# One long store for fifteen rounds of rows, and the first chunk of keys in one load

## The diff under test

Before, every round wrote its 128 rows of 256 bytes from one tile, in a store of its own, and the tile was written again once that store had landed. After, the tile holds all 16 rounds; rounds 0 to 14 leave in one store, issued once round 14 has been scaled, in which each partition's fifteen rows lie side by side (3,840 bytes), and round 15 leaves in a second one. The first chunk of keys comes in one load of 25.6 KB per partition, where it came in four of 6.4 KB. Those who use this chunk waited for all four pieces before, and wait for the one load now.

```diff
@@ -27,7 +27,6 @@
 
     COLS = 4
 
-    KEY_PIECES = [(0, 25), (25, 50), (50, 75), (75, 100)]
     VALUE_PIECES = [(0, 24), (24, 40), (40, 50)]
 
     TURNS = [(0, 1), (1, 4), (4, 8), (8, 12), (12, 16)]
@@ -45,7 +44,7 @@
     values_v = values.rearrange("(q r) (o i) d -> r q o (i d)", r=ROUNDS, o=PARTS)
     mask_v = mask.rearrange("(q r) x -> q r x", r=ROUNDS)
     target_v = target.rearrange("(q r) d -> q r d", r=ROUNDS)
-    out_v = out.rearrange("(q r) d -> r q d", r=ROUNDS)
+    out_v = out.rearrange("(q r) d -> q r d", r=ROUNDS)
 
     ctx = ExitStack()
     with ctx:
@@ -74,7 +73,7 @@
         credit = sb("credit", [P, 4])
         crossed = sb("crossed", [P, 2, D])
         mixed = sb("mixed", [D, P])
-        out_sb = sb("out_sb", [P, D])
+        out_sb = sb("out_sb", [P, ROUNDS, D])
         target_sb = sb("target_sb", [P, ROUNDS, D])
         target_r = sb("target_r", [D, P])
         target_t = sb("target_t", [D, ROUNDS * P])
@@ -98,7 +97,6 @@
 
         keys_in = [sem(f"keys_in{c}") for c in range(CHUNKS)]
         values_in = [sem(f"values_in{t}") for t in range(RT)]
-        key_pieces_in = sem("key_pieces_in")
 
 
         rest_in = [sem(f"rest_in{n}") for n in range(1, len(VALUE_PIECES))]
@@ -150,9 +148,7 @@
                     for rest in rest_in:
                         sp.sem_inc(rest, 16)
 
-            for i0, i1 in KEY_PIECES:
-                sp.dma_start(key_sb[0][:, i0:i1, :].rearrange("p i d -> p (i d)"),
-                             keys_v[0, 0, :, i0 * D:i1 * D]).then_inc(key_pieces_in, 16)
+            load_keys(0, 0, True)
             load_keys(0, 1, True)
             sp.dma_start(mask_raw[:, :, :], mask_v).then_inc(mask_in, 16)
             sp.dma_start(wv_sb[:, :], w_value).then_inc(wv_in, 16)
@@ -222,7 +218,7 @@
                     own[:, :].unsqueeze(1).to_broadcast([P, LI, TB]), ALU.mult).then_inc(spread_ready[t], 1)
 
             def body(r, first, ahead):
-                pool.wait_ge(keys_in[0], 16 * (r + 1))
+                pool.wait_ge(keys_in[0], 16 * (r + 2))
                 multiply(r + 1, 0)
                 for t in range(RT):
 
@@ -231,7 +227,7 @@
                         multiply(r + 1, 1)
                     spread_weights(r, t, first)
 
-            pool.wait_ge(key_pieces_in, 16 * len(KEY_PIECES))
+            pool.wait_ge(keys_in[0], 16)
             multiply(0, 0)
             pool.wait_ge(keys_in[1], 16)
             multiply(0, 1)
@@ -288,13 +284,13 @@
                 nc.vector.tensor_reduce(out=shift[:, :], in_=scores[:, :], axis=AX.X, op=ALU.max,
                                         negate=True).then_inc(shift_ready, 1)
 
-            dve.wait_ge(key_pieces_in, 16 * len(KEY_PIECES))
+            dve.wait_ge(keys_in[0], 16)
             chunk(0, 0)
             dve.wait_ge(keys_in[1], 16)
             chunk(0, 1)
             softmax(0)
             with dve.Fori(1, ROUNDS) as r:
-                dve.wait_ge(keys_in[0], 16 * r)
+                dve.wait_ge(keys_in[0], 16 * (r + 1))
                 chunk(r, 0)
                 dve.wait_ge(keys_in[1], 16 * (r + 1))
                 chunk(r, 1)
@@ -371,15 +367,17 @@
                 act.wait_ge(picked, RT * (r + 1))
                 nc.scalar.copy(mixed[:, :], mixed_ps[0:D, 0:P]).then_inc(mixed_copied, 1)
 
-            def store_out(r, first):
+            def scale_out(r):
                 act.wait_ge(out_ready, r + 2)
                 act.wait_ge(recip_ready, r + 1)
-
-                if not first:
-                    act.wait_ge(out_stored, 16 * r)
-                nc.scalar.mul(out_sb[:, :], out_ps[:, 0:D], recip[:, 0:1]).then_inc(out_copied, 1)
-                act.wait_ge(out_copied, r + 3)
-                act.dma_start(out_v[r], out_sb[:, :]).then_inc(out_stored, 16)
+                rows = out_sb[:, r, :] if isinstance(r, int) else (
+                    out_sb[:, bass.ds(r, 1), :].rearrange("p r d -> p (r d)"))
+                nc.scalar.mul(rows, out_ps[:, 0:D], recip[:, 0:1]).then_inc(out_copied, 1)
+
+            def store_out(r0, r1):
+
+                act.wait_ge(out_copied, r1 + 2)
+                act.dma_start(out_v[:, r0:r1, :], out_sb[:, r0:r1, :]).then_inc(out_stored, 16)
 
             def raw_mask(r):
                 if isinstance(r, int):
@@ -401,7 +399,7 @@
 
                 if left and not last:
                     copy_weights(r + 1, False)
-                store_out(r, first)
+                scale_out(r)
                 if left == 2:
                     cast_mask(r + 2, raw_mask(r + 2), False)
 
@@ -430,8 +428,11 @@
 
             act.sem_inc(target_staged, 2)
             body(ROUNDS - 2, False, 1, last=True)
+
+            store_out(0, ROUNDS - 1)
             body(ROUNDS - 1, False, 0)
-            act.wait_ge(out_stored, 16 * ROUNDS)
+            store_out(ROUNDS - 1, ROUNDS)
+            act.wait_ge(out_stored, 32)
 
         @block.tensor
         def _(pe):
```

## The program it belongs to

```python
# B = 2048, L = 200, D = 64
q = target_key @ W_target.T
k = jnp.einsum('bld,ed->ble', item_keys, W_item)
v = jnp.einsum('bld,ed->ble', item_values, W_value)
scores = jnp.einsum('bd,bld->bl', q, k) / jnp.sqrt(D)
scores = scores + -1e8 * (1.0 - mask)
w = softmax(scores, axis=1)
out = jnp.einsum('bl,bld->bd', w, v)      # (2048, 64)
```

## Where the time went without the edit

| | us or share |
|---|---|
| Time, median of 3 runs | 507.64 (507.51 to 508.26) |
| The profiled execution's own time | 507.89 |
| Its span in the profile | 505.8 |
| VectorE (DVE) busy | 393.8, 78% |
| GpSimd (POOL) busy | 308.4, 61% |
| TensorE matmul (PE) busy | 238.9, 47% |
| ScalarE (ACT) busy | 79.8, 16% |
| HBM traffic over the span | 212.52 MB, 420 GB/s |

### Profiler output for the unedited kernel

The page is one execution under the profiler, slowest core; times in us unless marked ns, Lnnn a source line. Parts: engine busy times, 40 slices in busy tenths (PEclk is TensorE's granted clock), DMA queues, the critical chain, the costliest instruction groups (busy, mean ns, idle before and its releaser), DMA issues.

```text
span 505.8 us, 15504 instructions
## 1 busy us (share of the span) xinstructions
PE 238.9 (47%) x6751; PEld 212.1 (42%) x6751; DVE 393.8 (78%) x129; ACT 79.8 (16%) x295; POOL 308.4 (61%) x99
## 2 busy tenths in 40 slices
PE   2026354545735465145534355534355434455377
PEld 1015343544634465144533245433354433445366
DVE  1997898777887777998959778796878959779743
ACT  1031030302103021030212111021210212102021
POOL 1616777555776555957395573947739387483920
PEclk9999597666566666576766967678585675757597
DMA  8999999999999999999999999999999999999995
GB/s 347 416 431 426 429 434 430 428 421 429 431 441 423 423 427 423 415 408 434 435 436 422 422 429 431 439 427 426 421 432 432 434 426 419 433 427 440 417 425 219
DMA packets 17429, 212.52 MB, mean 420 GB/s; under 512 B 4080, under 2 KB 4240, under 8 KB 5264
## 3 DMA queue, kind: packets, MB, share of 16 engines
q1 hardware_dynamic: 14912, 211.77, 98.5%
q10 hardware_dynamic: 2512, 0.69, 0.6%
HBM read 211.93 MB, written 0.52 MB: 420 GB/s over the span
## 4 chain that ended last, share of the span: by engine, by line
DMA 48%; DVE 22%; issue 12%; PE 10%; POOL 4%; SPq 2%; ACT 1%; POOLq 0%; DVEq 0%
DMA key<-in_r_item_keys 24%; DMA value<-in_r_item_values 24%; DVE dots L279 15%; PE cross L495 7%; DVE key L274 7%; POOL key L210 4%; PE placed_ps L480 1%; PE mixed_ps L504 1%; SPq L147 1%; PE query L449 1%; SPq L136 0%; SPq L154 0%; ACT weights L361 0%; SPq L197 0%; ACT crossed L368 0%
## 5 line engine op out<-in xcount | busy, mean ns | idle before, releaser
L495 PE MATMUL cross<-value,spread 128*32 128x64 f32 x6400 | 164.3, 285 | 176.3 <-issue 74.5
L279 DVE TENSOR_REDUCE dots<-key 128x100 f32<-128x6400 f32 x32 | 218.2, 6820 | 18.1 <-POOL key L210 17.3
L495 PEld LDWEIGHTS cross<-value,spread 128*32 128x32 f32 x6400 | 152.7, 154 | 185.3 <-issue 164.6
L220 POOL TENSOR_TENSOR spread<-weights,own 128x1600 f32<-128x1600 f32 x60 | 171.7, 2884 | 74.2 <-ACT weights L361 74.2
L274 DVE TENSOR_TENSOR key<-key,query 128x4480 f32<-128x4480 f32 x32 | 154.3, 4821 | 75.7 <-DMA key<-in_r_item_keys 66.2
L210 POOL TENSOR_TENSOR key<-key,query_sb 128x1920 f32<-128x1920 f32 x32 | 136.4, 4263 | 100.0 <-DMA key<-in_r_item_keys 89.8
L368 ACT COPY crossed<-cross 128x64 f32<-128x64 f32 x64 | 13.1, 213 | 225.7 <-PE cross L495 225.5
L350 ACT ACTIVATE exps_sb<-scores,shift 32x200 f32<-32x200 f32 x64 | 29.4, 459 | 70.8 <-DVE recip L268 62.8
L480 PE MATMUL placed_ps<-exps_sb,place 128*128 128x200 f32 x128 | 32.6, 409 | 12.8 <-ACT exps_sb L350 9.3
L480 PEld LDWEIGHTS placed_ps<-exps_sb,place 128*128 128x128 f32 x128 | 26.9, 233 | 14.3 <-ACT exps_sb L350 9.5
L449 PE MATMUL query<-w_query,target_r 64*128 64x64 f32 x36 | 12.0, 434 | 40.8 <-DVE key L274 40.1
(11 more groups left out here) (32 smaller groups left out, 38.8 us busy)
## 6 DMA issues: line engine op xcount, KB each, us to landing
value<-in_r_item_values SPq DMA_DIRECT2D x63, 1600.0 KB, 21.8
key<-in_r_item_keys SPq DMA_DIRECT2D x31, 3200.0 KB, 17.1
key<-in_r_item_keys SPq DMA_DIRECT2D x4, 800.0 KB, 7.1
mask_raw<-in_r_mask SPq DMA_DIRECT2D x1, 1600.0 KB, 20.0
value<-in_r_item_values SPq DMA_DIRECT2D x1, 768.0 KB, 11.7
out<-out_sb ACTq DMA_DIRECT2D x16, 32.0 KB, 8.5
value<-in_r_item_values SPq DMA_DIRECT2D x1, 512.0 KB, 12.3
target_sb<-in_r_target_key SPq DMA_DIRECT2D x1, 384.0 KB, 19.9
```

What stands on the lines that cost most here:

```text
L220: nc.gpsimd.tensor_tensor(spread[:, t, :, :], weights[:, t, :].unsqueeze(2).to_broadcast([P, LI, TB]), own[:, :].unsqueeze(1).to_broadcast ...
L279: nc.vector.tensor_reduce(out=dots[:, c * CI:(c + 1) * CI], in_=key_sb[c][:, :, :], axis=AX.X, op=ALU.add).then_inc(summed, 1)
L495: last = nc.tensor.matmul(cross[t % 2][q:q + TB, 0:D], spread[:, t, i, :], value_sb[t][:, i * D:(i + 1) * D], start=(i < COLS), stop=(i >= ...
```

## On the chip

Slower: a run takes 0.64% more time than it did.

The kernel after takes 510.98 us (median of 6 runs, 510.93 to 511.51), the kernel before 507.58 us beside it. The ratio is 1.0064, with a 95% interval of 1.0051 to 1.0077: some 3.3 us slower. The profiled execution after took 511.39 us, its span is 509.3 us.

The account below looks back on a forecast made before the run. Loads were taken to bound the kernel, their queue holding the sixteen DMA engines for 98.5% of the span. 507.64 - 1.2 (stores) - 0.1 (fewer key pieces) + 3.5 (idle engines) = 509.8 us, range 505.9 to 513.0.

Parts of the forecast that it names:

- This chain: At the start: target's head lands late behind key pieces, VectorE starts late, next keys are asked late, engines idle; 3.5 us taken.
- The delay of target: Head of target, beside 25.6 KB key packets, lands at 13 to 15 us instead of 10; 3 to 5 us idle.
- 13 turns on each engine: Target's head and the two weights take some 13 turns, each small packet seeming to wait for one large, 0.8 to 1 us.
- The slack: Before the next keys are asked at 23.99 us: next to no slack, so no later slack returns the idle time.
- the dry point: About 10,000 KB asked before the next keys, some 24.4 us at 420 GB/s, so the engines run dry near 26.5 us.
- about 2 us from asking to first bytes: For the next key load: about 2 us between SyncE's asking and first bytes, leaving next to no slack.
- The stores: Some two thousand 256-byte pieces become 128 of 3,840 bytes: 1.2 us gained, while the bytes still move among the last loads.
- fewer pieces of keys: First chunk of keys in one load: fewer pieces may save another 0.1 us.

## Afterwards

### Why the prediction was right, and where three of its terms were off

**The time.** 509.8 us was forecast, with 505.9 to 513.0 as the range and slower as the likeliest side. The kernel went from 507.58 to 510.98 us.

**The main cause.** The first chunk of keys as one load, with 25.6 KB packets where there were 6.4 KB ones, makes the small load of target's first rounds, which ScalarE issues beside it, land 13.8 us after its issue, where it took 8.3. The query needs it, VectorE starts at 17.79 instead of 12.29 us, and SyncE may ask for the next keys at 29.49 instead of 23.99 us. By then all that had been asked has been delivered, and the sixteen DMA engines stand idle for some 3 us, from about 27.5 to 30.4 us, in a kernel that is bound by them. With the single load alone the kernel took 512.08 us against 508.21 and showed the same 3 us of idle engines; with both parts of the change, but the head of target issued ahead of the keys in their own queue, it took 508.35 us, level with before. This chain was the prediction's, and each link of it is in the trace.

**The delay of target was taken too small.** The prediction counted 13 turns on each engine, the packets of the two weights and of target's head, each of which waits for one packet of keys, 0.8 to 1 us long. It put the landing at 13 to 15 us, a delay of 3 to 5 us, and took 3.5. The delay was 5.5 us, and target was there at 15.6 us. The turns were as counted: in the kernel after, 208 small packets on 16 engines, 13 on each, start between 3.2 and 15.2 us, one for each of the 208 packets of the other queue. At about 1 us each they were at the upper end of the size taken, and none began before 3.2 us, which is what put the landing past 15 us. The length of a turn goes with the packets beside it: 0.28 us beside 6.4 KB packets, 0.52 us beside 12.8 KB ones, 1 us beside 25.6 KB ones. The Trainium skill, page "DMA: Bandwidth & Descriptors", section "Queues, rings and completion order", says that each DMA engine takes turns between its queues and changes only at packet boundaries; by that rule, the trace agrees, at all three lengths. What the profile counts as a packet was here one row of a load or the 4 bytes that signal its completion. Length is not the whole of it. With four loads of 25.6 KB packets target was there at 12.42 us, 2.3 us later than before and 3.2 us earlier than with the one load. There the first weight passed ahead of the keys, and every load adds 16 packets to the count, one per engine (14,528 packets in the queue of keys and values with these four loads, 14,480 with the one), so an estimate by turns is that some small packets meet a short signal instead of a large packet. How the 3.2 us divide, no run shows.

**The slack was not near zero.** The prediction put the dry point near 26.5 us, took about 2 us from asking to first bytes, and so left next to nothing. No run shows the 2 us: the late keys were asked at 29.49 us and their first packets started between 30.4 and 30.5, 1 us later. The engines ran dry near 27.5 us. So an estimate from these two is that asking may come as late as about 26.5 us, some 2.5 us later than before. Two runs bear it out: with four loads cut by partitions the next keys were asked at 26.30 us and the kernel took 508.55 us against 508.82 (ratio 0.9980 to 1.0008); with two pieces they were asked at 25.68 us and it took 508.85 against 508.82 (0.9987 to 1.0020). Some of the slack may not be free: in the first 100 us both kernels moved 0.4 MB less than the kernel before, 0.9 us at the full rate, which their times do not show. The two misses nearly cancel: 5.5 less 2.5 is 3.0 us of idle engines, where 3.5 was taken. That the term came out so near is luck.

**The stores gave nothing that the runs could see.** 1.2 us was taken for the cost of some two thousand 256-byte packets over that of their bytes, from the 3.0 us that the profile puts down to their queue. With the long store alone the kernel took 508.57 us against 508.21 (ratio 0.9995 to 1.0021), so at most 0.25 us was gained. The share of a queue is the time in which its packets were under way; from 60 to 480 us the core moves 427 GB/s with the 2,016 packets of the stores and without them, so no time of the engines came free beyond that of the bytes, and the bytes only move to the end. The Trainium skill, page "DMA: Bandwidth & Descriptors", section "Specifications", names 512 bytes as the least transfer for full rate; no run here shows a cost in time of the 256-byte rows in these stores. The 0.1 us taken for fewer pieces of keys is below what any run here resolves.

Without the stores' 1.2 us the sum would have been 511.0 us.

### What to carry to other kernels

A small load that the first compute waits for shares the engines with whatever bulk load stands in the other queue, packet by packet: count its packets per engine, and give each the time of one bulk packet. Put it ahead of the bulk in the same queue (2.3 us to land here, where it took 8.3 and 13.8), or keep the bulk's first packets short, before cutting down the number of issues. In a kernel bound by its loads, ask of each early delay whether the next load is still asked for before the queue runs dry; here a delay of 2.3 us cost no time that could be measured, and one of 5.5 us cost some 3.3 us. Small stores in the shadow of a full queue cost their bytes, and merging them gained nothing that this measurement could see.

### What the runs showed of the hardware that was not expected

- Small packets and the packets of a full queue beside them went one for one: 208 against 208 in 12 us beside 25.6 KB ones, 62 against 61 in 2 us beside 12.8 KB ones. Beside 6.4 KB ones an engine starts a small one every 0.28 us, yet 17 of the 208 came only after 8 us, and the load landed with them. Why is left open.
- The second weight, a load with one row per engine, lands at 5.95 us with four short pieces and at 5.73 us with four loads of long packets, but at 7.30 us with two pieces and at 7.47 us with one load. It doesn't go by the packets' length alone; what else the late cases share is that the second chunk of 3,200 KB was asked at 1.2 to 1.7 us, and not at 2.8 to 3.3 us. No run tells these apart from the number of loads.
- A DMA written as four runs that lie side by side went out as one run: 14,480 packets, not 384 more.
